# A recurrent decoder kernel: fewer matmuls in TensorE's step, its loop over eight pairs, and 16 unused matmuls at the head of each turn

## The edit

TensorE's loop body holds eight pairs of steps, and opens with 16 unused 128-column matmuls. Within a step, the S update is issued as three matmuls over one, one or two, and two or one chunks, where it was four of one chunk. The product of the Gram matrix with itself was a sum of three matmuls in PSUM; one is left, GpSimd adds `eye_ab * n2` to `gram` in `gram_in`, and VectorE forms `q_one = gram_in * n2 + product`, which ScalarE scales. The unused matmul at the end of the step is gone, one of 64 columns stands behind `mk_rows`, and the one before the `k_bd` product has 64 columns in place of 128. VectorE's and GpSimd's loops hold four pairs.

```diff
+UNROLL = 4
+BURST = 16
+BURST_AT = 8
+FILL = 64
...
-            def s_update(m_old, cs):
-                for c in cs:
-                    last = mm(st_bank[:, c * P:(c + 1) * P], flat_p, m_old[:, c, :], start=False, stop=False,
-                              skip_group_check=True)
-                return last
-
-            def keep_busy(to):
-
-                mm(to[:, 2 * P:3 * P], block_ones[:, :], ident[:, :], start=True, stop=True)
+            def s_update(m_old, lo, hi):
+                return mm(st_bank[:, lo * P:hi * P], flat_p, m_old[:, lo:hi, :].rearrange("p c n -> p (c n)"),
+                          start=False, stop=False, skip_group_check=True)
+
+            def keep_busy(to, n):
+
+                mm(to[:, 2 * P:2 * P + n], block_ones[:, :], ident[:, 0:n], start=True, stop=True)
...
-            with pe.Fori(0, L // PAIR) as i:
-                for par in range(PAIR):
+            with pe.Fori(0, L // PAIR // BURST_AT) as turn:
+                for _ in range(BURST):
+                    keep_busy(bank[0], P)
+                for k in range(BURST_AT * PAIR):
+                    i, par = turn * BURST_AT + k // PAIR, k % PAIR
...
                     mk_rows(next_rows(1 - par, ROWS), m_old)
+                    keep_busy(bank[0], FILL)
...
-                    s_update(m_old, (0, 1))
+                    s_update(m_old, 0, 1)
...
-                    s_update(m_old, (2,))
+                    early = 3 - par
+                    s_update(m_old, 1, early)
...
-                    s_update(m_old, (3,)).then_inc(s_ready, 1)
+                    s_update(m_old, early, C).then_inc(s_ready, 1)
...
-                    keep_busy(y1_bank)
+                    keep_busy(y1_bank, FILL)
...
                     pe.wait_ge(mb_ready, t + 1)
-                    pe.wait_ge(eyen_ready, t + 1)
-                    mm(up_bank[:, 2 * N:3 * N], flat_g, eye_bn[:, :], start=True, stop=False)
-                    mm(up_bank[:, 2 * N:3 * N], flat_g, gram[:, :], start=False, stop=False)
-                    mm(up_bank[:, 2 * N:3 * N], ident[:, :], eye_n4[:, :], start=False, stop=True).then_inc(gram2_ready, 1)
-                    keep_busy(bank[0])
+                    pe.wait_ge(bd_ready, t + 1)
+                    mm(up_bank[:, 2 * N:3 * N], flat_g, gram[:, :], start=True, stop=True).then_inc(gram2_ready, 1)
...
+                dve.wait_ge(gram2_ready, t + 1)
+                dve.wait_ge(in_ready, t + 1)
+                v.scalar_tensor_tensor(q_one[:, :], gram_in[:, :], n2, up_bank[:, 2 * N:3 * N],
+                                       ALU.mult, ALU.add).then_inc(q1_ready, 1)
                 dve.wait_ge(eps_ready, i + 2)
                 invert(par, t + 2 * PAIR)
...
-            with dve.Fori(0, L // PAIR) as i:
-                for par in range(PAIR):
+            with dve.Fori(0, L // PAIR // UNROLL) as turn:
+                for k in range(UNROLL * PAIR):
+                    i, par = turn * UNROLL + k // PAIR, k % PAIR
                     step(par, i * PAIR + par, i)
...
-                act.wait_ge(gram2_ready, t + 1)
+                act.wait_ge(q1_ready, t + 1)
                 act.wait_ge(r5_ready, t + 1)
-                a(q_now[:, :], bank[5][:, 2 * N:3 * N], ACT.Copy, scale=r5).then_inc(q_ready, 1)
+                a(q_now[:, :], q_one[:, :], ACT.Copy, scale=r5).then_inc(q_ready, 1)
...
-                pt(gram_bd[:, :, :], spread(gram[:, :], 2, B), mask_cb[:, :, :], ALU.mult)
-                pt(eye_n4[:, :], eye_ab[:, :], n4.broadcast_to([P, N]), ALU.mult).then_inc(eyen_ready, 1)
+                pt(gram_bd[:, :, :], spread(gram[:, :], 2, B), mask_cb[:, :, :], ALU.mult).then_inc(bd_ready, 1)
+                pt(eye_n[:, :], eye_ab[:, :], n2.broadcast_to([P, N]), ALU.mult).then_inc(eyen_ready, 1)
+                pool.wait_ge(eyen_ready, t + 1)
+                pt(gram_in[:, :], gram[:, :], eye_n[:, :], ALU.add).then_inc(in_ready, 1)
...
-            with pool.Fori(0, L // PAIR) as i:
-                for par in range(PAIR):
+            with pool.Fori(0, L // PAIR // UNROLL) as turn:
+                for k in range(UNROLL * PAIR):
+                    i, par = turn * UNROLL + k // PAIR, k % PAIR
                     step(par, i * PAIR + par, i)
```

More of the change, by code:

```diff
@@ L153, in decoder_kernel @@
         eye_ab = sb("eye_ab", [P, N])
-        eye_n4 = sb("eye_n4", [P, N])
+        eye_n = sb("eye_n", [P, N])
+        gram_in = sb("gram_in", [P, N])
+        q_one = sb("q_one", [P, N])
         eye_bc = sb("eye_bc", [P, N])
@@ L296, in decoder_kernel @@
         ebn_ready, ka4_ready = sem("ebn_ready"), sem("ka4_ready")
-        rowu_ready, gramu_ready, gram_ready = (
-            sem("rowu_ready"), sem("gramu_ready"), sem("gram_ready"))
+        rowu_ready, gramu_ready, gram_ready, bd_ready = (
+            sem("rowu_ready"), sem("gramu_ready"), sem("gram_ready"), sem("bd_ready"))
         n4_ready, n5_ready, r5_ready, y1_ready, y2_ready = (
             sem("n4_ready"), sem("n5_ready"), sem("r5_ready"), sem("y1_ready"), sem("y2_ready"))
-        wbd_ready, gram2_ready, eyen_ready = sem("wbd_ready"), sem("gram2_ready"), sem("eyen_ready")
-        q_ready, pbd_ready, kbd_ready = sem("q_ready"), sem("pbd_ready"), sem("kbd_ready")
+        wbd_ready, gram2_ready, eyen_ready, in_ready = (
+            sem("wbd_ready"), sem("gram2_ready"), sem("eyen_ready"), sem("in_ready"))
+        q1_ready, q_ready, pbd_ready, kbd_ready = sem("q1_ready"), sem("q_ready"), sem("pbd_ready"), sem("kbd_ready")
         s_ready, sb_ready, now_ready, yt_ready, gated = (
@@ L529, in _ @@
             for _ in range(WARM):
-                keep_busy(up_bank)
+                keep_busy(up_bank, P)
             pe.wait_ge(eps_ready, 1)
@@ L587, in _ @@
                     pe.wait_ge(mb_ready, t + 1)
-                    pe.wait_ge(eyen_ready, t + 1)
-                    mm(up_bank[:, 2 * N:3 * N], flat_g, eye_bn[:, :], start=True, stop=False)
-                    mm(up_bank[:, 2 * N:3 * N], flat_g, gram[:, :], start=False, stop=False)
-                    mm(up_bank[:, 2 * N:3 * N], ident[:, :], eye_n4[:, :], start=False, stop=True).then_inc(gram2_ready, 1)
-                    keep_busy(bank[0])
+                    pe.wait_ge(bd_ready, t + 1)
+                    mm(up_bank[:, 2 * N:3 * N], flat_g, gram[:, :], start=True, stop=True).then_inc(gram2_ready, 1)
             pe.wait_ge(pbd_ready, LEAD + L)
             pe.wait_ge(sb_ready, LEAD + L)
-            s_update(m_t[1], range(C)).then_inc(s_ready, 1)
+            s_update(m_t[1], 0, C).then_inc(s_ready, 1)
             pe.wait_ge(now_ready, L + 1)
```

## What the kernel has to compute

```
def newton_schulz(G):
    X = G.T / (norm(G) + 1e-07)
    A = X @ X.T
    Bm = b * A + c * (A @ A)
    return (a * X + Bm @ X).T

def step(S, m, x, k, q, dt):
    eps = dt / (1 + dt * sum(k * k))
    err = einsum('bdn,bn->bd', S, k) - x
    m = 0.9 * m + (eps * err)[..., None] * k[:, None, :]
    S = S - newton_schulz(m)
    y = einsum('bdn,bn->bd', S, q)
```

## The kernel as it stood

| what | value |
|---|---|
| time, median of 3 | 1557.12 us (1516.16 to 1567.12) |
| profiled execution | 1519.2 us |
| its span | 1517.5 us |
| mean granted TensorE clock | 0.69 of 2.4 GHz |
| TensorE matmul busy | 1420.4 us, 94% |
| VectorE busy | 686.9 us, 45% |
| ScalarE busy | 507.0 us, 33% |
| GpSimd busy | 430.0 us, 28% |
| TensorE's share of the chain that ended last | 87% |

### Its profile

One profiled execution on the slowest core, in us unless ns is written; L12 is line 12 of the kernel. 1 busy time (PEld: TensorE's weight loads), 2 busy tenths in 40 slices (PEclk: granted clock), 3 DMA queues, 4 the chain that ended last, 5 costly groups with the idle time before them and its releaser, 6 DMA issues.

```text
span 1517.5 us, 29891 instructions
## 1 busy us (share of the span) xinstructions
PE 1420.4 (94%) x9960; PEld 1084.4 (71%) x9960; DVE 686.9 (45%) x2189; ACT 507.0 (33%) x1500; POOL 430.0 (28%) x1543
## 2 busy tenths in 40 slices
PE   3989999999999999999999999999899999989994
PEld 1467888878878887888888778888756666666552
DVE  6486344434344443434444464344345655643223
ACT  1345333333333333333333353333034444422121
POOL 0025333333333333333333353333111111202112
PEclk8999555555555555555555595555899999979997
DMA  3031000000000000000000000000030100141012
GB/s 103 1 113 35 0 0 0 0 1 0 0 0 0 0 0 1 0 0 0 0 0 0 1 0 0 0 0 0 29 154 16 31 15 15 42 167 32 30 42 66
DMA packets 15917, 34.03 MB, mean 22 GB/s; under 512 B 6944, under 2 KB 10912, under 8 KB 14688
## 3 DMA queue, kind: packets, MB, share of 16 engines
q1 hardware_dynamic: 13760, 28.04, 5.5%
q0 software_dynamic: 2112, 5.51, 1.2%
HBM read 29.87 MB, written 5.51 MB: 23 GB/s over the span
## 4 chain that ended last, share of the span: by engine, by line
PE 87%; DVE 5%; issue 3%; ACT 3%; DMA 1%; POOL 1%; POOLq 0%; DVEq 0%; SPq 0%; ACTq 0%
PE bank L512 16%; PE spread_banks L620 6%; PE spread_banks L551 5%; PE bank L544 4%; PE bank L518 4%; PE spread_banks L518 4%; PE bank L589 4%; PE bank L501 4%; PE bank L591 3%; PE bank L579 3%; PE bank L590 3%; PE bank L604 3%; DVE g_row L977 3%; PE spread_banks L791 2%; PE bank L489 2%
## 5 line engine op out<-in xcount | busy, mean ns | idle before, releaser
L977 DVE SCALAR_TENSOR_TENSOR g_row<-bank,phase,eps_row 128x128 f32<-128x128 f32 x112 | 39.3, 351 | 269.1 <-PE bank L544 269.1
L512 PE MATMUL bank<-outer,p_bd 128*128 128x128 f32 x448 | 147.8, 456 | 0.0
L512 PE MATMUL bank<-m_b,p_bd 128*128 128x128 f32 x456 | 147.0, 449 | 0.2 <-POOL p_bd L1513 0.2
L1513 POOL TENSOR_TENSOR p_bd<-q_now,mask_b 128x128 f32<-128x128 f32 x112 | 45.4, 406 | 300.9 <-ACT q_now L1329 300.9
L1329 ACT ACTIVATE q_now<-bank,cols 128x16 f32<-128x16 f32 x112 | 30.6, 273 | 290.1 <-PE bank L591 290.1
L512 PEld LDWEIGHTS bank<-outer,p_bd 128*128 128x128 f32 x448 | 104.2, 304 | 31.9 <-issue 31.0
L512 PEld LDWEIGHTS bank<-m_b,p_bd 128*128 128x128 f32 x456 | 106.9, 306 | 12.2 <-issue 10.6
L620 PE MATMUL spread_banks<-tables,arena 128*112 128x375 f32 x256 | 106.0, 499 | 9.2 <-ACT arena L1364 7.1
L1076 DVE TENSOR_REDUCE arena<-spread_banks 112x1 f32<-112x375 f32 x128 | 70.0, 547 | 80.6 <-PE spread_banks L620 79.8
L551 PE MATMUL spread_banks<-g_row,block_ones 32*128 32x128 f32 x896 | 85.9, 471 | 13.6 <-DVE g_row L977 4.9
L551 PEld LDWEIGHTS spread_banks<-g_row,block_ones 32*128 32x128 f32 x896 | 54.6, 289 | 61.5 <-DVE g_row L977 61.5
(11 more groups left out here) (277 smaller groups left out, 3206.8 us busy)
## 6 DMA issues: line engine op xcount, KB each, us to landing
tables<-in_w_r SPq DMA_DIRECT2D x8, 1536.0 KB, 11.5
arena<-in_ctx_t SPq DMA_DIRECT2D x8, 375.0 KB, 3.1
rows_dram<-in_c_zero SPq DMA_DIRECT2D x1, 1792.0 KB, 8.3
arena<-rows_dram POOLq DMA_DIRECT2D x14, 128.0 KB, 2.3
out_dram<-w_out POOLq DMA_DIRECT2D x14, 128.0 KB, 2.0
arena<-in_w_shared SPq DMA_DIRECT2D x1, 1536.0 KB, 7.5
mask_i<-in_mask SPq DMA_DIRECT2D x8, 187.5 KB, 3.7
arena<-in_xt SPq DMA_DIRECT2D x1, 896.0 KB, 4.8
```

Of the source, the lines that this page charges most:

```text
L512: last = mm(st_bank[:, c * P:(c + 1) * P], flat_p, m_old[:, c, :], start=False, stop=False, skip_group_check=True)
L977: v.scalar_tensor_tensor(g_row[:, :], e_bank[:, 0:P], phase[:, par:par + 1], eps_row[:, :], ALU.mult, ALU.mult).then_inc(g_ready, 1)
```

## A guess before measuring

The 112-step loop was taken to bound the kernel, with TensorE's pace following its clock. Seven turns of 7 + 45 + 7.3 x 7.5 = 107 us make 749; with 552 outside, 1300 us, range 1170 to 1440.

## On the chip

Run time went down by 16.2%.

The changed kernel takes 1275.66 us (four runs, 1269.09 to 1281.80), the kernel before 1542.89 us (four runs, 1516.16 to 1567.12). The ratio is 0.8378, with a 95% interval of 0.8265 to 0.8492: 16% faster. The prediction was 1300 us, in a range of 1170 to 1440. The profiled execution took 1281.52 us, with a span of 1279.9 us and a mean granted clock of 0.848 where it was 0.690.

A forecast was written before the change was run, and what follows sets the result against it.

The forecast's parts named there:

- brought TensorE's clock back to 2.4 GHz: Head of each turn of TensorE's loop: each of the seven bursts was taken to lift the clock.
- the holding time of 45 us: After each burst in the 112-step loop: the higher clock was taken to hold about 45 us, as before.
- The step at 2.4 GHz: One step of the 112-step loop at the higher clock: 5.8 us before, 5.1 to 5.2 expected, with half the low-clock gain.
- The detour through GpSimd and VectorE: Multiply-adds added on the way to p_bd: lengthen it by about 0.5 us, which the earlier product pays for.
- The step at 1.2 GHz: One step of the 112-step loop at the lower clock: 9.06 us before, 7.5 us expected.
- the added 64-column matmul: In TensorE's queue within a step: claimed to fall into a wait for g_row; no separate size given.
- The turn: One turn of TensorE's loop: 7 + 45 + 7.3 x 7.5 = 107 us, seven of them 749 us.
- 7 us of burst: Unused matmuls opening each turn of TensorE's loop: 16 x 0.45 = 7 us each at the lower clock.
- The case that the prediction gave for a clock that holds throughout: Whole kernel if the higher clock held through the loop: 552 + 112 x 5.2 + 25 = 1160 us.
- the 25 us put down in it for the bursts: Last term of the 1160 us sum, added to 552 + 112 x 5.2: 25 us in all.

## Afterwards

### Why the prediction came out right

**The main cause.** The time fell because bursts of 16 unused matmuls at the head of every 16 steps brought TensorE's clock back to 2.4 GHz, as forecast, in a shorter queue of matmuls that kept it for a while. Without the bursts the changed kernel takes 1442 us and stays at a granted clock of 0.50 from 146 to 970 us; with them it takes 1276. The other part is the thinner queue itself: at 1.2 GHz a step takes 8.0 us where it took 9.08, which with the longer loops makes the kernel before, 1517 us beside this run, into 1442.

**The bursts alone did not do it.** Put into the old queue, with the other engines' loops as they were, they gave 1536 us (four runs, 1466 to 1551) against 1518 (seven, 1513 to 1565). The clock rose there too, but fell again after one to seven steps. The prediction took the holding time of 45 us from the old queue and carried it over to the new one, without seeing that this time depends on the queue. In the changed kernel the six stretches that began at a burst lasted 24 to 85 us, on average 61.

**The step at 2.4 GHz.** 5.1 to 5.2 us were forecast, 5.04 measured. Only one matmul of the Gram product is left ahead of the four that read w_bd: 0.54 us from its start to theirs at the low clock, where four had taken 2.00 us. The detour through GpSimd and VectorE (gram_in, q_one) was covered, as forecast: the first S update, which needs its result, starts right behind the matmuls ahead of it, with no wait.

**The step at 1.2 GHz was mis-sized.** 7.5 us were forecast, 8.0 measured. The failed term is the added 64-column matmul, said to fall into a wait for g_row. At 2.4 GHz it cost nothing: with it taken out the step stayed at 5.04 us. At 1.2 GHz TensorE was nearly full there: g_row was written at 303.93 us and its spread could start only at 304.49, behind that matmul. With it taken out, the low step took 7.51 us. About 34 low steps, those at the turns included, times 0.5 us make 17 us.

**The turn.** A turn of TensorE's loop, 16 steps, was forecast as 7 us of burst, 45 us high and 7.3 low steps: 107 us. Measured from the second turn to the seventh (213.2 to 749.2 us) it is also 107.2 us on average, but by other terms. Head and burst cost 8.6 us, of which 2.6 are the turn of TensorE's long loop, left out of the sum. The low steps were longer, and over these five turns the high clock lasted 56 us on average, 11 more than forecast. These errors cancelled, and that the forecast came within 2% is luck to that extent. The remaining 24 us between 1300 and 1276 lie mostly in the last turn, which stayed at 2.4 GHz for all of its 16 steps and ended after about 89 us, its burst included.

**What ended the high clock.** The prediction treated its length as a property of the clock. Much of it follows the other engines' loops. In the changed kernel the clock also fell at two turns of TensorE's own loop, but the burst there took that back at once; the four falls that lasted stand at the turn of another engine's loop, two where only VectorE's and GpSimd's turn and two where ScalarE's turns. With VectorE's and GpSimd's loops over one pair the first two were gone (1256 us). With ScalarE's loop also turning together with TensorE's, right ahead of the burst, all of them were (1184.92 us, no low step). The case that the prediction gave for a clock that holds throughout, 1160 us, is thus nearly real: the 25 us put down in it for the bursts should have been about 60, seven times the 8.6 us of a head and burst.

What ended the clock in the first two falls isn't settled. The turn of the loops of four pairs, a delay of about 0.4 us, stands in the middle of each of TensorE's seven turns, and in three of them the high clock went on past it. With the added 64-column matmul taken out, the first fall came in step 6, at no loop's turn, and the turn at step 24 ended nothing. The kernel before, whose loops turn at every pair, had its first fall in the same step 8, near 152 us.

The Trainium skill, in "TensorE: Matmul & The Clock Gate", section "What's actually happening", says that the default state is throttled and that activity releases the throttle. The trace agrees in the bursts, and disagrees with the reading that a busy engine is enough: for 712 us of the kernel before TensorE was 98% busy at 1.2 GHz. The same page, section "Why this matters for your kernels", advises against idle gaps of TensorE between its matmuls. The trace agrees at ScalarE's turn, where the clock fell during a stop of 3.05 to 3.38 us or right behind it, but in the old queue, and twice in the changed kernel, the clock also fell in the middle of steps with no such stop.

### What to carry to other kernels

When an engine at half clock looks 98% busy, ask what its step costs at either clock before counting its instructions: here 3 us of each step hung on the clock and 1 us on the queue. Here a burst of matmuls restored the clock at a price of 6 us, but paid only where the steps behind it kept it, so thin the queue first and look at where the clock falls again. Put every stop that can't be avoided (table loads, turns of long loops) right ahead of the burst; that, with VectorE's and GpSimd's loops back over one pair, was worth 91 us more here, for two constants changed.

### What was unexpected of the hardware

- TensorE at 1.2 GHz was busy for 56.0 of 56.0 us in one stretch and did not rise; bursts of 16 unused 128-column matmuls, 5.6 us back to back, lifted it at all six turns at which it was low. Without them it stayed low for 824 us.
- The longer queue kept the high clock less well than the shorter one: one to seven steps of 5.8 us behind each of its seven bursts, against 4 to 16 steps of 5.04. Which of the matmuls taken out made the difference was not tried. The longer queue also let the clock rise now and then with no burst, as near 868 us in the kernel before.
- The turn of a loop is not free when its body is long: 2.6 us on TensorE with eight pairs, and 2.28 us on ScalarE with 14 pairs, ahead of a table load of 1.28 us. For VectorE and GpSimd four pairs cost 0.4 us a turn (a step of 5.43 in place of 5.07), but saved some each pair: 5.04 us a high step against 5.13.
